# Decay levels ordered ahead of the suffix sums, and the input's integers taken from centred values

## What was changed

In the scan: TensorE makes the decays of tile 1 before it turns channel 1, and the decays of tile 2 and the levels of tile 1 before the suffix sums; ScalarE takes decay(2) and the far blocks of tile 1 before esuf. In the quantization: VectorE subtracts the mean from both halves and takes the largest absolute centred value right after each half's statistics; the root enters by small products. The rounded values are turned in f32 with MAGIC still in them, tile by tile, and ScalarE takes it off while it copies them to SBUF. ScalarE also makes x2 (centred times root), and GpSimd makes gsc. GpSimd makes kblk and vblk ahead of norm 2's roots, no longer held back by `g_act`.

```diff
@@ gpsimd
             rstd_of(1, 0, slice(0, 2))
             rstd_of(1, 1, slice(2, 4))
-            for half in range(2):
-                rstd_of(2, half, slice(2 * half, 2 * half + 2))
             pool.wait_ge(kcol_ready, 1)
-            pool.wait_ge(g_act, 1)
             pool.tensor_tensor(kblk[:], ...).then_inc(kv_blk, 1)
             pool.wait_ge(vrow_ready, 1)
-            pool.wait_ge(g_act, 3)
             pool.tensor_tensor(vblk[:], ...).then_inc(kv_blk, 1)
+            for half in range(2):
+                rstd_of(2, half, slice(2 * half, 2 * half + 2))
+            for half in range(2):
+                pair = slice(2 * half, 2 * half + 2)
+                pool.wait_ge(amax_ready, half + 1)
+                pool.tensor_tensor(gsc[:, pair], amax[:, pair, None].broadcast_to([P, 2, 2]),
+                                   wscale[:, None, 0:2].broadcast_to([P, 2, 2]), ALU.mult).then_inc(gsc_ready, 1)
@@ scalar
             far_blocks(0)
+            decay(2)
+            far_blocks(1)
             act.wait_ge(gsuf_ready, 1)
             do(esuf[:], ...).then_inc(esuf_ready, 1)
-            decay(2)
             decay(3)
-            far_blocks(1)
...
             def turned_input(half):
                 act.wait_ge(xqT_ps, half + 1)
-                do(xqT[:, half * 2 * P:(half + 1) * 2 * P], bank[6 + half][:].bitcast(BF16)[:, 0:2 * P],
-                   ACT.Copy).then_inc(xqT_sb, 1)
+                do(xqT[:, half * 2 * P:(half + 1) * 2 * P], bank[6 + half][:, 0:2 * P], ACT.Identity,
+                   bias=magic[:, 1:2]).then_inc(xqT_sb, 1)
+
+            def scaled_residual(half):
+                act.wait_ge(centred_ready, 2 * half + 2)
+                act.wait_ge(rstd_ready[1], half + 1)
+                for t in (2 * half, 2 * half + 1):
+                    do(x2[:, t], centred[:, t], ACT.Copy, scale=rstd[:, 1, t:t + 1]).then_inc(x_ready[1], 1)
 
+            scaled_residual(0)
             turned_input(0)
             act.wait_ge(gsc_ready, 1)
             gated(0)
             gated(1)
             turned_input(1)
+            scaled_residual(1)
@@ vector
             for half in range(2):
                 dve.wait_ge(res_ps[1], 2 * half + 2)
                 norm_stats(2, halves[half], in_banks(0, 1))
+                for t in halves[half]:
+                    V.tensor_scalar(centred[:, t], in_banks(0, 1)(t), mv[:, 1, t, 0:1], None,
+                                    ALU.subtract).then_inc(centred_ready, 1)
+                dve.wait_ge(centred_ready, 2 * half + 2)
+                V.tensor_reduce(cenmax[:, 2 * half:2 * half + 2], centred[:, 2 * half:2 * half + 2], AX.X, ALU.max,
+                                apply_absolute_value=True).then_inc(cenmax_ready, 1)
             for half in range(2):
-                norm_apply(2, half, tt, in_banks(0, 1), x2)
-                dve.wait_ge(x_ready[1], 2 * half + 2)
-                chain(V.tensor_reduce(amax[:, pair], x2[:, pair], AX.X, ALU.max, apply_absolute_value=True))
-                chain(V.tensor_scalar(amax[:, pair], amax[:, pair], 1e-5, 1.0 / 127.0, ALU.max, ALU.mult))
+                dve.wait_ge(cenmax_ready, half + 1)
+                dve.wait_ge(rstd_ready[1], half + 1)
+                chain(V.tensor_tensor(amax[:, pair], cenmax[:, pair], rstd[:, 1, pair], ALU.mult))
+                V.tensor_scalar(amax[:, pair], amax[:, pair], 1e-5, 1.0 / 127.0, ALU.max, ALU.mult).then_inc(amax_ready, 1)
+                dve.wait_ge(amax_ready, half + 1)
                 chain(V.reciprocal(ainv[:, pair], amax[:, pair]))
+                chain(V.tensor_tensor(ainv[:, pair], ainv[:, pair], rstd[:, 1, pair], ALU.mult))
                 for t in tt:
-                    last = V.tensor_scalar(xqf[:, t], x2[:, t], ainv[:, t:t + 1], MAGIC, ALU.mult, ALU.add)
-                chain(last)
-                V.tensor_scalar(xq[:, pair], xqf[:, pair], MAGIC, None, ALU.subtract).then_inc(xq_ready, 1)
-                V.tensor_scalar(gsc[:, pair, 0], amax[:, pair], wscale[:, 0:1], None, ALU.mult)
-                V.tensor_scalar(gsc[:, pair, 1], amax[:, pair], wscale[:, 1:2], None, ALU.mult).then_inc(gsc_ready, 1)
+                    V.tensor_scalar(xqf[:, t], centred[:, t], ainv[:, t:t + 1], MAGIC, ALU.mult, ALU.add).then_inc(xq_ready, 1)
@@ tensor
             decays(0)
+            decays(1)
             turn_channels(1)
-            decays(1)
             levels(0)
+            decays(2)
+            levels(1)
             ...   # the suffix sums
-            decays(2)
-            levels(1)
             decays(3)
...
             for half in range(2):
-                pe.wait_ge(xq_ready, half + 1)
                 for t in (2 * half, 2 * half + 1):
-                    last = turn(bank[6 + half][:].bitcast(BF16)[:, t % 2 * P:(t % 2 + 1) * P], xq[:, t], identb[:])
+                    pe.wait_ge(xq_ready, t + 1)
+                    last = turn(bank[6 + half][:, t % 2 * P:(t % 2 + 1) * P], xqf[:, t], ident[:])
```

More of the change, by code:

```diff
@@ L189, in decoder @@
         amax, ainv = sb("amax", [P, NT]), sb("ainv", [P, NT])
+        centred, cenmax = sb("centred", [P, NT, D]), sb("cenmax", [P, NT])
         xqf = sb("xqf", [P, NT, D])
-        xq = sb("xq", [P, NT, D], BF16)
         xqT = sb("xqT", [P, T], BF16)
@@ L289, in decoder @@
         gsc_ready = sem("gsc_ready")
+        amax_ready = sem("amax_ready")
+        centred_ready, cenmax_ready = sem("centred_ready"), sem("cenmax_ready")
         xq_ready = sem("xq_ready")
@@ L814, in _ @@
                 dve.wait_ge(down_ps, 2 * half + 2)
+                dve.wait_ge(x_ready[1], 2 * half + 2)
                 for t in halves[half]:
```

## The program it belongs to

```python
dt = softplus(ssm[..., -1]);  A = -exp(A_log)
def step(h, inp):                       # the scan, 64 states, 256 channels
    x_t, B_t, C_t, dt_t = inp
    h = exp(A * dt_t) * h + x_t[:, :, None] * (B_t[:, None, :] * dt_t)
    return h, einsum('bds,bs->bd', h, C_t)
...
x = layernorm(x + attn(x));  x = layernorm(x + xattn(ctx, x))
def act_quant(x):
    scale = 127 / clip(max(abs(x), axis=-1), 1e-5)
    return clip(round(x * scale), -128, 127) / scale
x = layernorm(x + bitlinear(silu(bitlinear(x, w_gate)) * bitlinear(x, w_up), w_down))
```

## Where the time went without the edit

| | us |
|---|---|
| median of 3 runs (lowest, highest) | 166.89 (165.64, 167.39) |
| the profiled execution: its own time | 165.98 |
| its span on the slowest core | 164.2 |
| spans of the 8 cores | 161.5 to 164.2 |
| TensorE busy (matmul) | 138.8 (85%) |
| VectorE busy | 85.4 (52%) |
| ScalarE busy | 67.8 (41%) |
| GpSimd busy | 36.4 (22%) |

### Its profile

How to read it: one execution, slowest core, us unless ns; L and a number is a source line. 1 busy time by engine, 2 the same in 40 slices (tenths; PEclk the granted TensorE clock), 3 DMA queues, 4 the chain that set the end, 5 groups by cost and what they waited for, 6 DMA issues and landing times.

```text
span 164.2 us, 2969 instructions; the slowest of 8 cores (161.5 to 164.2 us)
## 1 busy us (share of the span) xinstructions
PE 138.8 (85%) x1149; PEld 90.6 (55%) x1149; DVE 85.4 (52%) x275; ACT 67.8 (41%) x127; POOL 36.4 (22%) x55
## 2 busy tenths in 40 slices
PE   0499989899976768889999996998878999999980
PEld 0245454688722324635556543553454899999980
DVE  0064364889499896336674743335964413121134
ACT  3048474522764438432424254411261475323310
POOL 8405044401132111760154251002002000000002
PEclk9999999999999999999999999999999999999997
DMA  4999999930000000000000000000000000000001
GB/s 111 218 297 316 311 336 327 326 144 0 6 0 0 0 0 0 4 0 0 2 2 4 0 4 0 4 0 0 0 0 0 0 4 2 0 0 4 0 0 32
DMA packets 2656, 10.08 MB, mean 61 GB/s; under 512 B 433, under 2 KB 1105, under 8 KB 2258
## 3 DMA queue, kind: packets, MB, share of 16 engines
q1 hardware_dynamic: 2498, 9.62, 18.9%
q10 hardware_dynamic: 144, 0.26, 0.7%
HBM read 9.75 MB, written 0.13 MB: 60 GB/s over the span
## 4 chain that ended last, share of the span: by engine, by line
PE 65%; DVE 17%; ACT 5%; issue 4%; DMA 3%; POOL 3%; POOLq 0%; DVEq 0%; ACTq 0%
PE bank L1355 10%; PE bank L1337 10%; PE bank L1174 7%; PE bank L1187 4%; DMA w_in<-in_w_in 3%; PE bank L935 3%; PE bank L930 3%; PE bank L1148 3%; PE bank L1220 3%; DVE stats L649 2%; PE bank L964 2%; ACT decay_mem L443 2%; DVE x L660 2%; DVE hid_mem L800 2%; ACT hq_mem L443 2%
## 5 line engine op out<-in xcount | busy, mean ns | idle before, releaser
L389 POOL TENSOR_TENSOR rstd<-var,minus_half 128x2 f32<-128x2 f32 (+1 forms) x12 | 7.5, 624 | 79.5 <-DVE var L654 79.3
L832 DVE CUSTOM_DVE_ANT_0 level_mem<-bank,s_pack_sel 128x256 bf16<-128x256 f32 (+1 forms) x32 | 16.5, 555 | 13.7 <-PE bank L1174 13.6
L443 ACT ACTIVATE level_mem<-bank 128x512 f32<-128x512 f32 (+2 forms) x30 | 12.5, 435 | 20.7 <-PE bank L1337 17.0
L930 PE MATMUL bank<-warm 128*128 128x512 bf16 x78 | 19.3, 380 | 0.0
L1355 PEld LDWEIGHTS bank<-experts,level_mem 128*128 128x128 f32 x144 | 18.6, 191 | 1.0 <-ACT level_mem L443 0.2
L1355 PE MATMUL bank<-experts,level_mem 128*128 128x128 f32 x144 | 18.9, 276 | 0.0
L1337 PE MATMUL bank<-x5T,experts 128*128 128x256 f32 x72 | 18.5, 382 | 0.0
L1174 PE MATMUL bank<-chan_mem 32*128 32x256 f32 (+1 forms) x64 | 16.3, 521 | 1.0 <-DVE smax L832 1.0
L913 DVE SCALAR_TENSOR_TENSOR hq_mem<-bank,gates,hq_mem 128x128 f32<-128x128 f32 x16 | 5.6, 351 | 18.4 <-PE bank L1355 18.4
L443 ACT ACTIVATE decay_mem<-bank 128x896 f32<-128x896 f32 (+1 forms) x12 | 9.3, 809 | 13.8 <-PE bank L1187 10.1
L1337 PEld LDWEIGHTS bank<-x5T,experts 128*128 128x128 f32 x72 | 12.4, 191 | 1.5 <-ACT x5T L443 0.5
(11 more groups left out here) (242 smaller groups left out, 249.6 us busy)
## 6 DMA issues: line engine op xcount, KB each, us to landing
experts<-in_w SPq DMA_DIRECT2D x3, 1536.0 KB, 22.0
s_pack_ffn<-in_pack_ffn SPq DMA_DIRECT2D x1, 768.0 KB, 11.8
s_pack_cross<-in_pack_cross SPq DMA_DIRECT2D x1, 748.0 KB, 14.1
s_pack_lev<-in_pack_lev SPq DMA_DIRECT2D x1, 576.0 KB, 8.6
s_pack_mem<-in_pack_mem SPq DMA_DIRECT2D x1, 560.0 KB, 12.6
s_pack_att<-in_pack_att SPq DMA_DIRECT2D x1, 512.5 KB, 15.2
s_pack_out<-in_pack_out SPq DMA_DIRECT2D x1, 448.0 KB, 9.4
s_pack_bc<-in_pack_bc SPq DMA_DIRECT2D x1, 320.0 KB, 6.8
```

The source lines that it names most:

```text
L389: pool.tensor_tensor(rstd[:, k - 1, tt], var[:, k - 1, tt], minus_half[:, tt], ALU.pow).then_inc(rstd_ready[k - 1], 1)
L443: return nc.scalar.activation(out_, in_, func, **kw)
L832: V.tensor_tensor_reduce(out=masked_scores[:, p % 4, 0:keys], in0=place_bank(p)[:, 0:keys], in1=tri_q[:, T - keys:], scale=1.0, scalar=NEG ...
L930: mmul(bank[free][:], warm[:, 0:P], warm[:], start=True, stop=True)
```

## A guess before measuring

One long dependent chain on every core, bound by TensorE and its bsuf wait in the scan and by VectorE in the quantization; 1.1 + 0.5 = 1.6 us, from 166.9 to 165.3 us, range 163.9 to 166.8.

## Timing with the edit

Faster: a run takes 0.87% less time than it did.

| | before | after |
|---|---|---|
| median of 15 runs each, us (lowest of each) | 166.80 (165.52) | 164.96 (164.19) |
| ratio of the runs, 95% interval | 1 | 0.9913 (0.9890 to 0.9935) |
| the profiled execution's own time, us | 165.98 | 165.39 |
| span of the slowest core, us | 164.2 (core 5) | 163.6 (core 3) |
| TensorE, VectorE, ScalarE, GpSimd busy, us | 138.8, 85.4, 67.8, 36.4 | 140.1, 83.5, 69.6, 37.3 |

The ratio takes 1.45 us off 166.80 (1.1 to 1.8 by the interval); the two medians are 1.84 us apart, at the edge of it. One of the 15 runs of the changed kernel took 186.26 us with four cores of one die at a lower clock, and the ratio leaves such slow runs out. The median of before that the prediction started from, 166.89, came from three runs.

What follows compares the result with a forecast made beforehand.

Steps and rivals of the forecast that it cites:

- The scan, predicted 1.1 us: Scan: earlier decays and levels and a sooner bsuf take 1.1 us off TensorE's path, carried to the end.
- the first level products start about 0.6 us sooner: Scan: decays(1) before channel 1's turn readies dec(1) about 0.6 us sooner; levels(0) starts near 22.2 instead of 22.84 us.
- TensorE's wait of 0.56 us for GpSimd's bsuf: Scan: bsuf ends near 27.6 instead of 29.17 us, so TensorE's wait of 0.56 us goes, less what its order leaves.
- The quantization, predicted 0.5 us: Quantization: the bf16 cast, gsc's two operations and its 1.01 us stall leave VectorE; hid starts 0.5 us sooner, not more.
- the first half's integers would come later: Quantization, VectorE: centring and maximum of both halves run before the roots, so half 0's integers come at 49.4 against 48.42 us.
- VectorE was free 0.4 us sooner than forecast: Quantization: the forecast had VectorE free at 50.8 us.
- the first half's turn, copy and Silu: Quantization: the first half's turn, ScalarE copy, gate product and Silu were to end near 51.5 us, letting hid start.
- The strongest case against: Quantization: kblk (1.08 us) stalls norm 1's second half, later integers push hid back 1 us; nil to slightly worse, 167.3 us.

## Looking back

### Why the prediction came out near the measured time, and where its steps missed

The main cause of the gain is the new order in the scan: with that order alone the kernel's ratio to the kernel before was 0.9913 (0.9880 to 0.9946), the same as for the whole change; the new quantization alone gave 0.9976 (0.9948 to 1.0005). Predicted was 165.3 us, a gain of 1.6; measured were 164.96 us and a gain of 1.45 us (1.1 to 1.8). That the total came so near is in part luck: the scan was worth more than forecast, and a gap that nobody forecast took part of it back. (The two parts' ratios taken together would give 0.989; by the intervals that does not differ from the 0.9913 of the whole.)

**The scan, predicted 1.1 us.** The forecast had two terms: the first level products start about 0.6 us sooner, as the second tile's decays are made earlier, and TensorE's wait of 0.56 us for GpSimd's bsuf goes. Both came. Counted from the first decay product, the first levels started 0.49 us sooner (2.97 instead of 3.46 us), and bsuf ended 1.56 us sooner (8.23 instead of 9.79), so that the wait is gone:

```profile
29.22 0.70 PE L1001 MATMUL bank<-token_mem,bsuf 128*128 128x256 f32 x2 [0.56 <-POOL bsuf L401]
...
27.51 0.60 PE L1018 MATMUL bank<-token_mem,bsuf 128*128 128x256 f32 x2
```

(First before, then after.) The size was low. On a core that nothing disturbs, 1.65 us came off: 1.39 up to the residual product (11.45 to 10.06 with the scan's order alone) and 0.26 behind it (12.20 to 11.93). Two terms of 0.27 us each were not in the sum; the last 0.06 us was not traced. They stand in the critical chain, the carry products (0.70 us before, 0.43 after) and the first outputs of tile 1 (0.49 and 0.22). Chain rows of before and then of after:

```profile
29.22 0.70 PE bank L1001 x2
...
31.54 0.49 PE bank L1012 x2
```

```profile
27.68 0.43 PE bank L1018 x2
...
31.23 0.22 PE bank L1029 x2
```

The first is what the carry products cost right behind a wait, over the wait itself. The second is another wait that the forecast had missed: on all eight cores of the kernel before the outputs of tile 1 waited 0.3 to 0.4 us for VectorE's copy of the first state (`hst`), after the change on none. The copy came late because a masked copy two operations ahead of it took 1.42 us (1.03 on core 6); in every profiled kernel with the new order it took 0.40 to 0.42. VectorE before and then after:

```profile
29.14 1.42 DVE L729 COPY_PREDICATED level_mem<-s_pack_lmask,level_mem 128x128 f32<-128x128 int16 x1 [0.90 <-ACT level_mem L443]
...
31.07 0.41 DVE L712 COPY hst<-bank 128x256 f32<-128x256 f32 x1
```

```profile
26.26 0.41 DVE L741 COPY_PREDICATED level_mem<-s_pack_lmask,level_mem 128x128 f32<-128x128 int16 x1
...
28.32 0.42 DVE L724 COPY hst<-bank 128x256 f32<-128x256 f32 x1
```

Before, the masked copy started together with GpSimd's product for the last tile (bt(3), 29.13 us, 1.27 us long); in the new order that product starts only after it (27.76). This is the same kind of collision as that of gsc with kblk, but it is read from the rows alone: no run takes it away by itself.

**A gap nobody predicted.** Moving TensorE's work forward also moved forward the point at which it needs its next 16 KB of instructions, and that block sat behind the experts' weights in the DMA engines. The first product that needs the block was due 11.0 us after the first decay product in the old order and 9.6 in the new one. In the changed kernel six cores of eight stopped for 0.26 to 1.32 us in the third block of level products, and started again 1.25 to 1.44 us after the block had landed. With the weights' load held back until the second tile's output, the block started 3.1 to 4.6 us sooner, no core stopped, and the kernel's ratio to the kernel before was 0.9827 (0.9785 to 0.9869) instead of 0.9913; the same hold in the kernel before changed nothing (1.0002, 0.9975 to 1.0029). With the old order 2 cores of 32 stopped there, for 0.38 us each. So the gap is in the main a cost of the new order beside that load, and it took back up to about 1.4 us of the slowest cores' gain. The Trainium skill, in "Runtime: NRT & Kernel Launch", section "Instruction fetch mechanics", says that the sequencer fetches blocks of 16 KiB over a DMA queue of its own while it runs the current one, and that the cost of crossing a block is "mostly hidden". This case's trace agrees on the queue and the size of the block; hidden it was not here, with 1.32 us on the slowest core.

**The quantization, predicted 0.5 us.** Measured 0.36 us, from the products with the gathered tokens to the first hid product (8.96 to 8.60). That the first half's integers would come later was foreseen, as 1.0 us; they were ready 6.15 us into this stretch instead of 5.39, so 0.76 later, as a half's centring took 0.60 us and not the 0.73 assumed. VectorE was free 0.4 us sooner than forecast (7.33 us into the stretch, not 7.77), but hid waited for the first half's turn, copy and Silu, which the forecast had put at 8.5 us and which ended at 8.6: that is the 0.13 us by which the term was too large. What was not seen is that the new order is a loss against doing less. In the kernel before, one GpSimd operation of 1.08 us (kblk) ran beside a VectorE operation on two columns that then took 1.01 us instead of 0.22; with only kblk and vblk moved ahead of the roots, the same stretch took 8.17 us and the kernel's ratio was 0.9943 (0.9915 to 0.9971). The new order of centring, maximum and root costs 0.43 us of those 0.80 back, since it puts the second half's centring (0.60 us) and maximum (0.42 us) in front of the first half's integers; the second half's statistics stood there before too. VectorE gets its work done sooner and then idles for the Silu, 1.26 us, and 1.52 on the slowest core. The Trainium skill, in "GPSIMD Engine Reference", section "Key points", says that GpSimd shares its SBUF interfaces with VectorE, with contention for VectorE instructions in a 2-port perf mode or with two SBUF inputs. The stall of 1.01 us agrees that the two engines hold each other up; which of the two cases it was, no run shows.

**The strongest case against, kblk stalling norm 1's second half and turning the gain to nil.** It did not happen: the application of that half took 0.73 us before and after, with kblk beside it. Only the small mkeep behind it grew, from 0.18 to 0.38 us, and vrow had slack. The application reads PSUM, while gsc's operands lie in SBUF; whether this is what spared it was not tried.

**The clock.** The prediction had no term for it. In the profiles of the four kernels with the old scan order (the kernel before, with the weights held, with the new quantization alone, with kblk and vblk moved alone), 9 of 32 cores were granted half the clock for 3.4 to 6.8 us from 5.6 to 6.0 us after the first decay product, at a cost of 0.95 us on core 6 of the kernel before. In the three with the new order none of 24 were at that place. TensorE's idle time ahead of the first levels was 0.79 us in the old order and 0.45 in the new one. This probably is part of why the held kernel gained 2.9 us (0.9827 of 166.75) where an undisturbed core gained 2.0, and it may be a part of the gain of the scan's order too, but it was counted only, and no run isolates it.

### What to carry to other kernels

When the order of a long unrolled stream is tightened, look on every core for gaps that the profile puts down to issue inside a run of instructions with no wait between them, and set them beside the landing of the instruction queue's packets: a bulk load that nobody needs yet can be held back, here for a ratio of 0.9827 instead of 0.9913. Measure a rewrite's parts apart from each other: here moving one GpSimd operation was worth 0.80 us in its stage, and the rewrite around it gave back 0.43. A fall of VectorE's busy time (85.4 to 83.5 us) says nothing when the first result it owes comes later. And where a small VectorE operation takes several times its usual time, look for a GpSimd operation that runs beside it: it happened twice here (gsc, 1.01 instead of 0.22 us, and the masked copy, 1.42 instead of 0.41), both times on the path.

### What the runs showed of the hardware

- A 16 KB packet of TensorE's instructions took 0.9 to 1.5 us with the weights held back and 0.9 to 1.8 beside them, but beside them it started 3.1 to 4.6 us later (changed kernel; 2.9 to 4.0 in the kernel before). From landing to the next instruction of a TensorE that was waiting for it passed 1.25 to 1.6 us (1.25 to 1.44 in the changed kernel, 1.4 to 1.6 with the scan's order alone).
- A wait of TensorE can cost more than itself. On one core a gap of 1.27 us was followed within 1.2 us by half the clock (1.2 GHz) for 3.4 us, and the stretch from the residual to the `gpad` products took 13.57 us instead of 11.93. That was one core of eleven with a gap; a gap of 1.32 us on another was followed by no fall.
- With the new quantization TensorE idles 1.21 us ahead of the turns, after warm-up products (before 0.64). In the profiles of kernels with it, 8 of 24 cores fell to half the clock there, with the old one none of 32. Four of the eight lost 0.2 to 0.4 us up to hid by it, the slowest core of the changed kernel 0.26 us (2.93 to 3.19 us from the first half's integers to hid). The windows of that core, the clock again ahead of the last two columns:

```profile
46.00:49.00 3.00, 1.78 (x9) 0.66 (x6) 2.72 (x15) 1.42 (x3) 0.94 (x3) 1.00 0.00 0
49.00:53.20 4.20, 3.65 (x10) 1.41 (x11) 2.61 (x7) 1.85 (x3) 0.16 (x1) 0.59 0.00 0
53.20:58.00 4.80, 3.92 (x25) 2.01 (x24) 4.08 (x10) 3.42 (x7) 0.00 (x0) 1.00 0.00 0
```
